# Weight preparation moved from a block of its own into the first turns of the software pipeline, with packed inputs and new stage orders

## The edit

`prepare` goes. The small weights are packed on the host into a few arrays (layout only), so that 37 loads become 10, and x and adj are laid out by partition. The raw weights lie in buffers of later phases (`e_t`, `attT`, `leak`, `vals`, `fin`, `bil`). The first x tile is loaded first, then the weights of gnn, then the others; x comes in three parts. Each product and fold is issued inside the first turn, next to the first stage that needs it, and waits only for its own loads. Beside that the steady order of all five engines and both run-length tables are new; which dependencies hold between stages is as before.

```diff
     "sync": """
-        dt.decay_out+ dt.decay_in+ gnn.stats att.add+ att.stats""",
+        att.add+ gnn.stats att.stats dt.decay_out dt.decay_in""",
     "tensor": """
-        att.logits1+ gate.project1+ gate.project2+ gate.project3+ slc.pooled0+ att.weights0+ gnn.messages1+
-        att.weights1+ hyd.y+ att.out+ hyd.out+ hyd.squares+ slc.pooled1+ hyd.token_rows+ slc.states+ hyd.add+
-        slc.statesT+ slc.sharesT0+ gnn.norm hyd.project_bc slc.sharesT1+ hyd.project_x0 slc.sharesT2+ dt.sum
-        hyd.project_x1 att.norm slc.sharesT3+ slc.norm hyd.project_x2 hyd.project_x3 slc.logits0 att.bilinear
-        dt.turn slc.logits1 att.values0 gnn.hidden0 att.values1 att.logits0 slc.logits2 gate.project0
-        gnn.hidden1 hyd.cb slc.logits3 gnn.messages0 hyd.transpose hyd.skip""",
+        slc.logits1+ att.values0+ gnn.hidden0+ att.values1+ att.logits0+ slc.logits2+ gnn.hidden1+ slc.logits3+
+        hyd.cb+ gate.project0+ gnn.messages0+ hyd.transpose+ hyd.skip+ gate.project1+ att.logits1+ att.weights0+
+        gate.project2+ gate.project3+ slc.pooled0+ gnn.messages1+ att.weights1+ hyd.y+ att.out+ hyd.out+
+        hyd.squares+ slc.pooled1+ hyd.token_rows+ slc.states+ hyd.add+ slc.statesT+ slc.sharesT0+ gnn.norm
+        hyd.project_bc slc.sharesT1+ hyd.project_x0 dt.sum slc.sharesT2+ hyd.project_x1 att.norm slc.sharesT3+
+        slc.norm hyd.project_x2 hyd.project_x3 slc.logits0 att.bilinear dt.turn""",
     "scalar": """
...
 FIRST_TURNS = {
     "sync": """
-        gnn*2 att gnn dt gnn dt gnn dt*2 att*2""",
+        gnn*3 dt*2 gnn dt att dt att*2 gnn dt*2""",
     "tensor": """
-        gnn*5 slc*3 gnn slc gnn*2 slc gnn slc*2 gnn slc*3 hyd slc*2 dt hyd slc*2 hyd slc*2 hyd*2 dt gnn slc*2
-        gate gnn gate gnn gate gnn hyd gate hyd*2 slc*2 gnn slc hyd*3 slc hyd gnn slc*2 hyd*2 slc hyd slc dt slc
-        hyd*2 slc gnn slc att hyd slc att*2 dt gate att slc att gnn slc gate*2 hyd att hyd*2 gnn slc gate att
-        slc hyd gnn hyd*2 att slc hyd slc att hyd*2 slc*2 gnn dt hyd*2 slc*2 hyd att slc hyd slc dt att*2 gnn
-        att*2 slc*2 hyd gnn hyd*2 gate gnn""",
+        gnn*5 slc*2 gnn slc*2 gnn*2 slc gnn slc*2 gnn slc*3 hyd slc*2 dt slc hyd gnn hyd slc hyd slc*2 dt hyd
...
                     if started(i - 1):
                         sp.wait_ge(*s["gnn_act"].at("adjacency", i - 1))
                     sp.dma_start(adj_a[:], adj_rows[:, bass.ds(i * TP, TP), :]).then_inc(adj_a_loaded, 16)
+                    if isinstance(i, int) and i == 0:
+                        for dst, src in slice_loads[2:]:
+                            sp.dma_start(dst, src).then_inc(slice_loaded, 16)
+                        for dst, src in loads:
+                            sp.dma_start(dst, src).then_inc(weights_loaded, 16)
+                        sp.wait_ge(cleared, CLEARED)
+                        sp.dma_start(decay_lines, dec[0:2 * NP, :]).then_inc(decay_cleared, 16)
...
-                sp.wait_ge(cleared, CLEARED)
-                sp.dma_start(decay_lines, dec[0:2 * NP, :]).then_inc(decay_cleared, 16)
+                sp.dma_start(X[:, 0:TP * F], t_in["x"][:, 0:TP * F]).then_inc(first_x_loaded, 16)
+                for dst, src in gnn_loads:
+                    sp.dma_start(dst, src).then_inc(gnn_weights_loaded, 16)
...
+                    if isinstance(i, int) and i == 0:
+                        dve.wait_ge(prod, PROD["gnn"])
+                        V.tensor_copy(w["gnn"][:], bank[2][:, 0:2 * F]).then_inc(ready, 1)
                     layer_rows("gnn", i, "rowsT")
+                    if isinstance(i, int) and i == 0:
+                        scale_weights()
+
+                def scale_weights():
+                    dve.wait_ge(slice_loaded, SLICE_LOADED)
+                    V.tensor_scalar(clamped_temp, temp, 1e-6, None, ALU.max).then_inc(clamped, 1)
+                    dve.wait_ge(weights_loaded, LOADED)
+                    V.tensor_scalar(w["conv"], w["conv"], 0.5, None, ALU.mult)
+                    V.tensor_scalar(w["conv_b"], w["conv_b"], 0.5, None, ALU.mult)
+                    V.tensor_scalar(w["norm"], w["norm"], 0.5, None, ALU.mult)
+                    for h in range(H):
+                        V.tensor_copy(w["states"][:, h, P:P + 1], w["ident"][:, 127:128])
+                    dve.wait_ge(prod, PROD["WT"])
+                    V.tensor_copy(WT, bank[2][:, 2 * F:3 * F]).then_inc(ready, 1)
+                    dve.wait_ge(clamped, 1)
+                    V.reciprocal(temp, clamped_temp).then_inc(ready, 1)
+
+                def make_logits():
+                    inv = broadcast(temp, 2, G)
+                    dve.wait_ge(prod, PROD["logits"])
+                    dve.wait_ge(ready, READY["inverse"])
+                    halves = row_logits.rearrange("p (k e g) -> p e k g", e=2, g=G)
+                    for e in range(2):
+                        products = bank[1 + 3 * e][0:1, :].rearrange("p (k e g) -> p e k g", e=2, g=G)[:, e]
+                        last = V.tensor_tensor(halves[:, e], products, broadcast(b_slice, 1, KT), ALU.add)
+                    last.then_inc(ready, 1)
+                    for e in range(2):
+                        parts = [ap.rearrange("p (k e g) -> p e k g", e=2, g=G)[:, e] for ap in (raw_logits, bank[6 + e][:, :])]
+                        V.tensor_tensor(parts[0], parts[1], inv.rearrange("p (k e) g -> p e k g", e=2)[:, e], ALU.mult)
+                    dve.wait_ge(ready, READY["row_logits"])
+                    V.tensor_tensor(row_logits.rearrange("p (h g) -> p h g", g=G), row_logits.rearrange("p (h g) -> p h g", g=G), inv[0:1],
+                                    ALU.mult).then_inc(ready, 1)
+                    dve.wait_ge(prod, PROD["aWT"])
+                    V.tensor_copy(w["states"][:, :, 0:P], bank[3][:, :].rearrange("p (h c) -> p h c", c=P))
+                    V.tensor_copy(aWT[:, 0:F - 1], bank[2][:, 3 * F:4 * F - 1])
+                    V.tensor_copy(aWT[:, F - 1:F], a_2).then_inc(ready, 1)
...
+                    if isinstance(i, int) and i == 0:
+                        dve.wait_ge(prod, PROD["row_logits"])
+                        V.tensor_copy(w["logits"][:], bank[5][:, :]).then_inc(ready, 1)
...
+                act.dma_start(X[:, TP * F:2 * TP * F], t_in["x"][:, TP * F:2 * TP * F]).then_inc(second_x_loaded, 16)
+                for dst, src in slice_loads[:2]:
+                    act.dma_start(dst, src).then_inc(slice_loaded, 16)
+                for name in ("in", "out", "fin"):
+                    act.dma_start(w[name][:].rearrange("p k n -> p (k n)"), t_in[f"w_{name}"]).then_inc(large_loaded, 16)
+                act.dma_start(X[:, 2 * TP * F:], t_in["x"][:, 2 * TP * F:]).then_inc(x_loaded, 16)
 
...
+                def multiply_weights():
+                    pe.wait_ge(slice_loaded, SLICE_LOADED)
+                    pe.wait_ge(ready, READY["gnn"])
+                    T.matmul(bank[2][:, 2 * F:3 * F], raw_W, w["fold"], start=True, stop=True).then_inc(prod, 1)
+                    for h in range(H):
+                        half = slice(64 * (h % 2), 64 * (h % 2) + 64)
+                        T.matmul(bank[6 + h % 2][:, h * G:(h + 1) * G], raw_x[half, h // 2, :], w_slice[half, :], start=True, stop=True)
+                    for h in range(H):
+                        half = slice(64 * (h % 2), 64 * (h % 2) + 64)
+                        last = T.matmul(bank[1 + 3 * (h % 2)][0:1, h * G:(h + 1) * G], bias_x[half, h // 2:h // 2 + 1], w_slice[half, :],
+                                        start=True, stop=True)
+                    last.then_inc(prod, 1)
+
+                def fold_logits():
+                    fold(bank[3][:, :], raw_fx, row_fx).then_inc(prod, 1)
+                    pe.wait_ge(ready, READY["WT"])
+                    T.matmul(bank[2][:, 3 * F:4 * F], a_12T, WT, start=True, stop=True).then_inc(prod, 1)
+                    pe.wait_ge(ready, READY["logits_raw"])
+                    fold(bank[5][:, :], raw_logits, row_logits).then_inc(prod, 1)
+
+                def fold_rest():
+                    pe.wait_ge(weights_loaded, LOADED)
+                    fold(bank[4][:, 0:3 * F], raw_u, row_u).then_inc(prod, 1)
+                    pe.wait_ge(ready, READY["aWT"])
+                    fold(bank[7][:, 0:2 * F], raw_att)
+                    T.matmul(bank[7][:, 2 * F:3 * F], WT, aWT, start=True, stop=False)
+                    T.matmul(bank[7][:, 2 * F:3 * F], a_1, WT, start=False, stop=True).then_inc(prod, 1)
+
                 def gnn_norm(i):
...
                 def gnn_hidden(c):
                     def stage(i):
+                        if c == 0 and isinstance(i, int) and i == 0:
+                            pe.wait_ge(ready, READY["gnn"])
                         pe.wait_ge(*s["gnn_act"].at("hidden0" if c else "rowsT", i))
                         for j in range(2):
                             n = 2 * c + j
```

(138 more changed lines are left out.)

278 lines of the change are left out of this document (61 added, 217 removed).

## The computation

```python
# layer 1 (32 graphs of 256 nodes)
h = x @ W_msg;  messages = (adj^T @ h) / max(deg, 1)
out = relu(x @ W_upd + messages + bias)
# layer 2
fx = x @ W_fx.T + b_fx;  xm = x @ W_x.T + b_x          # 8 heads of 64
sw = softmax((xm @ W_slice.T + b_slice) / temp)        # 64 slices
st = einsum(fx, sw) / (sw.sum + 1e-5);  ot = hydra(st)
out = einsum(ot, sw) @ out_w.T + out_b
# layer 3
h = feat @ W
logits = (h @ a_1)^T + h @ a_2 + (h @ a_12) @ h^T      # then leaky relu, mask, softmax
# layer 4: 256 dependent steps with gates i, c, o
```

## Where the time went without the edit

| | us |
|---|---|
| median of 3 runs | 1258.08 (1257.11 to 1258.9) |
| the profiled execution | 1256.95 |
| its span | 1255.2 |
| PE busy | 1083.8 (86%) |
| DVE busy | 901.0 (72%) |
| ACT busy | 552.6 (44%) |
| adj_a load (512 KB), issue to landing | 4.7 |
| recurrence: first rows operation to the end of the span | 807.0 to 1255.2 |

### One profiled run, no edit

One profiled execution on the slowest core, in us unless ns is written; L12 is line 12 of the kernel. 1 busy time (PEld: TensorE's weight loads), 2 busy tenths in 40 slices (PEclk: granted clock), 3 DMA queues, 4 the chain that ended last, 5 costly groups with the idle time before them and its releaser, 6 DMA issues. The chain is left out here.

```text
span 1255.2 us, 34047 instructions
## 1 busy us (share of the span) xinstructions
PE 1083.8 (86%) x10209; PEld 826.3 (66%) x10209; DVE 901.0 (72%) x3723; ACT 552.6 (44%) x1915; POOL 341.1 (27%) x348
## 2 busy tenths in 40 slices
PE   5489999999999999999999897478888887887885
PEld 2368788888878888887888685345555555555553
DVE  1376998898888889888987963366666666666665
ACT  0144555555455556545554542233333333333333
POOL 1125433443444344344433422000000000000000
PEclk9999999999999999999999998699999999999998
DMA  8301120111112021201200110000000000000000
GB/s 254 126 2 34 35 61 26 49 45 54 30 34 59 25 58 35 59 25 34 59 25 18 43 44 26 17 19 22 17 21 19 19 20 17 21 17 21 19 19 14
DMA packets 55882, 48.43 MB, mean 39 GB/s; under 512 B 6391, under 2 KB 50683, under 8 KB 55836
## 3 DMA queue, kind: packets, MB, share of 16 engines
q1 hardware_dynamic: 49940, 39.65, 11.2%
q10 hardware_dynamic: 5896, 8.20, 2.1%
HBM read 39.18 MB, written 8.65 MB: 38 GB/s over the span
## 5 line engine op out<-in xcount | busy, mean ns | idle before, releaser
L1872 PEld LDWEIGHTS bank<-h_parts,v_rec 128*128 128x128 bf16 x2304 | 75.0, 96 | 178.1 <-DVE h_parts L1747 177.9
L1872 PE MATMUL bank<-h_parts,v_rec 128*128 128x32 f16 x2304 | 100.1, 178 | 89.7 <-DVE h_parts L1747 89.7
L1856 PE MATMUL bank<-v_rec 128*128 128x384 bf16 x759 | 165.5, 327 | 0.0
L1435 PE MATMUL bank<-statesT,w_in 128*128 128x128 f32 x1152 | 148.1, 278 | 0.7 <-ACT statesT L1053 0.7
L1435 PEld LDWEIGHTS bank<-statesT,w_in 128*128 128x128 f32 x1152 | 139.1, 192 | 11.7 <-issue 9.5
L1819 POOL TENSOR_TENSOR rstd<-var,root 128x1 f32<-128x1 f32 x64 | 34.6, 540 | 397.8 <-DVE var L1714 397.8
L1792 ACT ACTIVATE factor<-bank 128x32 f32<-128x32 f32 x256 | 50.9, 199 | 203.5 <-PE bank L1877 203.5
L1741 DVE TENSOR_TENSOR_SCAN cell<-factor,addend 128x64 f32<-128x64 f32 x256 | 74.6, 291 | 74.6 <-ACT addend L1794 62.2
L1268 POOL TENSOR_TENSOR shares<-expo,ssum 128x512 f32<-128x512 f32 x64 | 79.5, 1244 | 150.3 <-DVE ssum L767 150.3
L1747 DVE TENSOR_TENSOR h_parts<-o_gate,tanh_c 128x32 f16<-128x32 f32 x256 | 49.3, 192 | 76.0 <-ACT tanh_c L1798 76.0
L1848 PE MATMUL bank<-rowsT,u_rec 128*128 128x128 f32 x384 | 91.2, 321 | 0.4 <-ACT rowsT L1786 0.4
(11 more groups left out here) (235 smaller groups left out, 2517.8 us busy)
## 6 DMA issues: line engine op xcount, KB each, us to landing
dec<-decay_scratch SPq DMA_DIRECT2D x32, 261.0 KB, 4.1
adj_a<-in_adj SPq DMA_DIRECT2D x16, 512.0 KB, 4.7
adj_t<-in_adj SPq DMA_DIRECT2D x16, 512.0 KB, 3.7
x_scratch<-X SPq DMA_DIRECT2D x32, 128.0 KB, 1.8
x_in<-x_scratch SPq DMA_DIRECT2D x64, 64.0 KB, 1.8
out<-x_out SPq DMA_DIRECT2D x64, 64.0 KB
w_in<-in_in_wT ACTq DMA_DIRECT2D x1, 2336.0 KB, 13.9
w_out<-in_hy_out_wT ACTq DMA_DIRECT2D x1, 1024.0 KB, 11.9
```

The source lines that it names most:

```text
L1435: last = T.matmul(psum[:, (j % KT) * 128:(j % KT + 1) * 128], w["in"][:, k, j * 128:(j + 1) * 128], statesT[:, k, :], start=(k == 0), stop ...
L1856: T.matmul(bank[6][:, C:4 * C], w["v"][:, 0, 0:F], w["v"][:, n, :], start=True, stop=True)
L1872: T.matmul(gates[q % 2][g][:, k * B:(k + 1) * B], w["v"][:, share, g * F:(g + 1) * F], h_parts[:, 0, :], start=False, stop=True, skip_grou ...
```

## On the chip

Faster: a run takes 0.8% less time than it did.

The changed kernel takes 1248.63 us (median of four runs; 1247.24 to 1249.87), against 1257.78 for the kernel before on the same chip: a ratio of 0.992, 95% interval 0.9908 to 0.9933, or 9.2 us. Its profiled execution has a span of 1246.0 us instead of 1255.2.

What follows compares the result with a forecast made beforehand. Dependencies were taken to bound the kernel from the first statistics to the steady turns, and PE in those turns, after a preparation that overlaps nothing. Sum: 1258.1 - 29.3 + 13.0 - 0.8 = 1241.0 us; range 1231 to 1250.

Steps and rivals of the forecast that it cites:

- The shift: Start of the pipeline: first statistics at about 5 us instead of 34.33, shifting the pipeline by 29 us.
- The give-back: First turn: preparation matmuls now standing there give back some 12 to 14 us of the 29; 13.0 in the sum.
- 20 us of products and folds: First turn: about 5 us of products, 9 of fx and logits folds, 6 for the rest ahead of the pooling.
- small waits: First turn: other small waits of PE take up perhaps 1 to 2 us more of the preparation.
- waiting for VectorE: First turn: the logits fold waits about 2 us for VectorE, which has row scaling and scaled products in front of it.
- The order: Steady turns: 1.3% idle, about 6 us over eleven turns, so little to gain; with the emptying zero to 1 us.
- The fx fold goes there free: Before slc's first transposes: PE idles 6.02 us there, so the fx fold costs nothing.
- The emptying: Late emptying: PE busy 5.50 of 10 us; new run lengths may be worth 1 us.

Runs made afterwards that it cites:

- the scaling later: Changed kernel with VectorE's wait for the last small loads, and scalings and copies behind it, moved behind the first slc stage's row products: 1246.85 us.

## Looking back

### Why the prediction was right in direction and too large in size

The kernel became faster because its preparation, which stood alone before the pipeline, now begins while the pipeline runs, with packed loads. With the order of before kept, these parts alone bring the start of the recurrence 12.1 us forward (808.0 to 795.9) and the time to 1246.4 us. The new order of the stages takes 2.8 us of that away at the same mark, and so the gain in time is 9.2 us (1257.78 to 1248.63). (The steady mark below is the start of the att statistics of the third pair, where the filling ends: 209.4 us before, 201.0 after. All marks are from one profiled execution of each kernel.) The predicted 1241 us was 7.6 too low. The range of 1231 to 1250 holds the measured 1248.6 with 1.4 us to spare, and by luck in part: the loads, 9.4 us, were left out, but the folds had been given 4.3 us too much.

The sum of the prediction was an earlier start by 29.3 us, of which the folds (the weight products that now stand in the first turn) give back 13.0, and a gain of 0.8 by the new order and the emptying. Term by term:

- The shift was right: the first statistics start 29.9 us earlier, at 4.40 us.
- The give-back was mis-sized, 13.0 against 21.5 us: 29.9 us at the first statistics are 8.4 at the steady mark. And it was made up of the wrong things. I had counted only the folds. With the large loads issued later and the old order kept, the kernel took 1236.76 us and the steady mark came 21.2 us early, so that the folds and all else cost 8.7 us in that kernel. The rest was loads and order. Nor do the terms I named add up to 13.0: 20 us of products and folds, less the whole 6.02 us of idle time and 1 to 2 us of small waits, plus 2 us of waiting for VectorE, are 14 to 15. The folds of the gnn weights, 2.1 us in the kernel before, had no place in them; in the changed kernel they cost nothing: done twice, they left the start of the first pair's hidden products at 15.6 us.
- Loads had no term, and this is the step that failed. I took one landing time, the first tile's, and treated all other loads as there when wanted. In the changed kernel 7.2 MB of large loads run on ScalarE's queue beside the small ones: adjacency lands at 13.88 us and the last small load at 28.34, and VectorE stands still before the latter for 9.07 us, while the second messages of the first pair wait for it. With the large loads issued later these are 8.4 and 11.3 us. It is worth 9.4 us at the steady mark with the old order (197.6 to 188.2; time 1246.40 to 1236.76 us), and 5.3 with the new one (201.0 to 195.7; time 1248.63 to 1243.01 us).
- The order was counted as a gain of 0.8 and is a loss: 3.4 us at the steady mark, and, when the kernel before was given the new tables alone, 5.5 us of the whole time (1264.57 us, ratio 1.0044, 1.0031 to 1.0058). That the steady turns could change little was sound: eleven of them take 482.0 us instead of 481.1. What I left out is that the tables also set the order of the filling, where TensorE is not full: at the second pair's pooling it now waits 2.54 us for GpSimd's shares, which it did not before.
- "The fx fold goes there free", in 6.02 us of idle time before slc's first transposes: this step was right. The folds of fx and the logits keep TensorE busy for about 8 us between the second messages and these transposes and cost 4.4 us there (the head start falls from 20.0 us at the second messages to 15.6 at the transposes). But the idle time of the filling as a whole did not shrink: 24.3 us before, 23.9 after. Moving work into idle time only pays if nothing else takes the idle time's place; here load waits did. When TensorE did its folds twice, 13.7 us of work came 7.9 us later at the steady mark, and everything done before 30.6 us came free.
- The emptying was to win up to 1 us and won 1.8 (117.5 to 115.7 us from the end of steady). I would not call it the tables' gain: of five kernels with the new order two took 115.6 and 115.7 us and three 117.4 to 117.8, and the old order took 117.2 to 118.0 in three, each in one execution.

The sum with measured terms: 29.9 - 8.7 (folds and the rest) - 9.4 (loads) - 3.4 (order) = 8.4 us at the steady mark, - 0.9 in the steady turns, + 1.8 in the emptying, 9.3 us in all. The shares of loads and order depend on which is taken away first, since the two overlap (8.7 us together if each is undone alone, 12.8 if both are).

Three of the four extra microseconds are there already when the first pair's pooling starts, and with 1.7 of these goes that TensorE ran some early matmuls faster in the one execution that was profiled (eight message matmuls in 1.16 us, against 2.09 us with the new order and the large loads later). What stays open is whether that comes back in every execution, where the last microsecond comes from, and which single exchange in the tables costs the most. No run separates the packing of the inputs from the move of the preparation either: both are in every kernel here that starts early.

### What to carry to other kernels

When a preparation is moved into a pipeline, give every load a landing time, not just the first: write down when each is needed, and issue nothing large on any queue until the small ones that the first stages wait for have landed: here that was worth 5.6 us of the time with one order and 9.6 with the other. Split a wait that covers several loads, and put what waits for the last one behind the work that does not need it. Change an order table and the structure in separate steps, since a table that looks neutral in the steady turns is also the order of the filling, where it cost 3.4 us in the one kernel and 6.1 in the other here.

### What the runs showed that was not expected

TensorE runs its early matmuls at half rate whether or not the record of the granted clock says so. In the changed kernel four instructions of the hidden layer, 128x256 each, took 2.04 us at 15.6 us, where the granted clock reads 1.00, and 1.03 us at 50.6 us; from 30 to 50 us it reads 0.50. The kernel before did the same work at the same half rate, until 65 us, with 1.00 in the record all the while:

```profile
41.60 2.08 PE L1368 MATMUL bank<-w_gnn,rowsT_gnn 128*128 128x256 f32 x4 [2.22 <-ACT rowsT_gnn L1053]
...
66.40 1.03 PE L1368 MATMUL bank<-w_gnn,rowsT_gnn 128*128 128x256 f32 x4
```

The instructions alone do not settle when the rate rises. The eight message matmuls of the first pair, first with only the large loads late, then with the old order as well:

```profile
20.17 2.09 PE L1357 MATMUL bank<-hid,adj_f 128*128 128x129 f32 x8
```
```profile
19.44 1.16 PE L1359 MATMUL bank<-hid,adj_f 128*128 128x129 f32 x8
...
30.28 2.08 PE L1299 MATMUL bank<-e_t,consts 128*128 128x512 f32 x2 [4.84 <-DVE attT L574]
```

In both kernels TensorE had been busy since 14.9 us with the same instructions. In the second it was slow again after the wait of 4.84 us before 30.28. The two rates are a factor of two apart. The Trainium skill's page "TensorE: Matmul & The Clock Gate", section "What's actually happening", has two clocks, 1.2 and 2.4 GHz, and the trace agrees with that ratio (2.04 against 1.03 us).

How much this costs can't be read off the waits. Up to the steady mark TensorE's work, the same instructions, is 170.7 us in the changed kernel, 168.1 with the old order, 170.6 with the large loads later, 172.1 with the scaling later and 165.1 with the old order and the large loads later, for 23.9, 23.3, 18.8, 20.0 and 16.8 us of idle time: taking idle time away left the work as it was in one kernel and lengthened it in another. The emptying shows it too: between kernels whose instructions and order there are equal it differs by 1 to 2 us; in the kernel with the scaling later the granted clock reads 0.67 in ten microseconds of it, and 0.81 in the same stretch of the changed kernel.
